# The router of eight experts with its matrices as TensorE weights and its logits turned afterwards

### What is the reference?

```python
feat = jnp.mean(x, axis=0)                      # x has a leading axis of one
w = jax.nn.softmax(feat @ Wr + br, axis=-1)     # 8 experts
h = jnp.einsum('bfd,edh->bfeh', x, W1) + b1
h = jax.nn.relu(_bn(h, g1, be1, m1, v1))
h = jnp.einsum('bfeh,ehk->bfek', h, W2) + b2
h = jax.nn.relu(_bn(h, g2, be2, m2, v2))
y = jnp.einsum('bfeh,ehd->bfed', h, Wo) + bo
return jnp.einsum('bfed,fe->bfd', y, w)
```

### What was edited?

The router's matrix becomes the weights (two feature halves of 16 columns, high and low), and the rows' high and low parts move past it: four products of 512 columns give the logits as 16 partitions by 512. A new ScalarE copy brings them from PSUM to SBUF (logitT), and four transposes on TensorE, one expert later and between its first and second layers, turn them to 128 rows by 16. The low part of the rows now also meets the low part of the matrix. Softmax on VectorE and the exponential on ScalarE move from expert 3 to expert 4. TensorE increments a semaphore of its own (logits_go) ahead of the transposes. In the first group VectorE forms the second expert's low part ahead of the softmax, ScalarE takes the exponential behind the second expert's activation, and the turn of the gates stands behind the second layer of expert 0 instead of ahead of it. The turned logits lie in bank 0 of p_f, the logits by row in bank 1.

```diff
--- before.py
+++ after.py
@@ -1836,7 +1836,9 @@
         p_h = [[m.ps(f"h{l}_{k}", [P, G]) for k in range(KT)] for l in range(2)]
         p_y = m.ps("y", [P, TPG, D])
         p_f = m.ps("f", [P, KT, G])
-        p_logit = p_f[:, 0, 0:TPG * 2 * NE].rearrange("p (j e) -> p j e", j=TPG)
+        p_logitT = p_f[0:2 * NE, 0, :]
+        p_logit = p_f[:, 1, 0:TPG * 2 * NE].rearrange("p (j e) -> p j e", j=TPG)
+        logitT = m.sb("logitT", [2 * NE, G], F32)
         p_gateT = p_f[0:BANDS, 1, :]
 
         raw_in = [m.sem(f"raw_in{r}") for r in range(4)]
@@ -1853,6 +1855,8 @@
         h_low = [m.sem(f"h_low{l}") for l in range(2)]
         softmax_in, normed_w = m.sem("softmax_in"), m.sem("normed_w")
         softmax_lo, zeroed = m.sem("softmax_lo"), m.sem("zeroed")
+        logitT_mm, logitT_done = m.sem("logitT_mm"), m.sem("logitT_done")
+        logits_go = m.sem("logits_go")
         SOFTMAX = 8
         ACC = 1 + NE
         order = [(l, step - l) for step in range(NE + LAYERS - 1) for l in range(LAYERS)
@@ -1921,13 +1925,18 @@
                 def route(g, u):
 
                     pe.wait_ge(f_low, KT * (g + 1))
+                    for k in range(KT):
+                        for part in (f_hi, f_lo):
+                            ins = pe.matmul(p_logitT, wr2[:, k, :], part[u][:, k, :],
+                                            start=(k == 0 and part is f_hi), stop=(k == KT - 1 and part is f_lo))
+                    ins.then_inc(logitT_mm, 1)
+
+                def turn_logits(g):
+                    pe.wait_ge(logitT_done, g + 1)
+                    pe.sem_inc(logits_go, 1)
                     for j in range(TPG):
-                        for k in range(KT):
-                            t = slice(j * P, (j + 1) * P)
-                            pe.matmul(p_logit[:, j, :], f_hi[u][:, k, t], wr2[:, k, :],
-                                      start=(k == 0), stop=False, skip_group_check=True)
-                            ins = pe.matmul(p_logit[:, j, 0:NE], f_lo[u][:, k, t], wr2[:, k, 0:NE],
-                                            start=False, stop=(k == KT - 1), skip_group_check=True)
+                        ins = pe.transpose(p_logit[:, j, :], logitT[:, j * P:(j + 1) * P],
+                                           keep["ident"][0:2 * NE, 0:2 * NE])
                     ins.then_inc(logit_mm, 1)
 
                 def turn_gates(g, u):
@@ -1996,8 +2005,9 @@
                 pe.wait_ge(prep, 2)
                 route(0, 0)
                 layer1(0, 0, 1)
+                turn_logits(0)
+                layer2(0, 0)
                 turn_gates(0, 0)
-                layer2(0, 0)
 
                 def group(g, u, i, more):
                     tiles = TPG if more else LAST_TILES
@@ -2008,6 +2018,8 @@
                             layer1(g + 1, 1 - u, e + 2 - NE)
                         if e == 0:
                             biases(g, tiles)
+                        if more and e == 4:
+                            turn_logits(g + 1)
                         if e < NE - 1:
                             layer2(g, e + 1, tiles)
                         elif more:
@@ -2035,6 +2047,10 @@
                     wait(act, h_mm[0], KT * NE * (g - 1))
                     for k in range(KT):
                         act.activation(f_hi[u][:, k, :], p_f[:, k, :], ACT.Copy).then_inc(f_high, 1)
+
+                def take_logits(g):
+                    act.wait_ge(logitT_mm, g + 1)
+                    act.activation(logitT[:, :], p_logitT, ACT.Copy).then_inc(logitT_done, 1)
 
                 def exponent(g, u):
                     act.wait_ge(softmax, SOFTMAX * g + 2)
@@ -2072,9 +2088,10 @@
                 act.wait_ge(prep, 1)
                 layer(0, 0, 0)
                 high_weights(3)
-                exponent(0, 0)
+                take_logits(0)
                 layer(0, 0, 1)
                 high_weights(4)
+                exponent(0, 0)
                 take_gates(0)
                 layer(1, 0, 0)
                 high_weights(5)
@@ -2096,6 +2113,8 @@
                         if more and e == 2:
                             take_f(g + 1, 1 - u)
                         if more and e == 3:
+                            take_logits(g + 1)
+                        if more and e == 4:
                             exponent(g + 1, 1 - u)
                         if more and e == 5:
                             take_gates(g + 1)
@@ -2207,9 +2226,9 @@
 
                 low_weights(2)
                 low(0, 0, 0)
+                low(0, 0, 1)
                 softmax_a(0)
                 softmax_b(0, 0)
-                low(0, 0, 1)
                 low_weights(3)
                 low_weights(4)
                 low(1, 0, 0)
@@ -2236,7 +2255,7 @@
                             norm(g + 1, 1 - u, i if u == 0 else i + 1)
                         if more and e == 2:
                             low_f(g + 1, 1 - u)
-                        if more and e == 3:
+                        if more and e == 4:
                             softmax_a(g + 1)
                             softmax_b(g + 1, 1 - u)
```

### Where does the old version spend its time?

The page is one execution under the profiler, slowest core; times in us unless marked ns, Lnnn a source line. Parts: engine busy times, 40 slices in busy tenths (PEclk is TensorE's granted clock), DMA queues, the critical chain, the costliest instruction groups (busy, mean ns, idle before and its releaser), DMA issues. The chain is left out here.

```text
span 4250.5 us, 74134 instructions
## 1 busy us (share of the span) xinstructions
PE 3943.1 (93%) x21542; PEld 3101.9 (73%) x21543; DVE 2693.5 (63%) x6459; ACT 1963.3 (46%) x3120; POOL 1641.8 (39%) x1585
## 2 busy tenths in 40 slices
PE   0689799999999999799999779999999999999999
PEld 0355466676667766577778668888888888888888
DVE  8555556666666666577777666656565656565655
ACT  5443332322332222232223256666666666666666
POOL 2577577777777777566666300000000000000000
PEclk9999999999999999899999989999999999999999
DMA  7666444444444444355555420000000000000000
GB/s 253 206 202 207 153 129 128 129 134 130 139 130 130 128 130 126 121 164 157 167 158 168 130 71 26 11 20 10 17 14 15 15 15 15 14 17 10 20 10 18
DMA packets 250455, 407.44 MB, mean 96 GB/s; under 512 B 43176, under 2 KB 185840, under 8 KB 250224
## 3 DMA queue, kind: packets, MB, share of 16 engines
q0 software_dynamic: 75072, 205.10, 16.6%
q1 hardware_dynamic: 172304, 195.76, 14.4%
q10 hardware_dynamic: 2848, 4.19, 0.3%
HBM read 326.01 MB, written 78.91 MB: 95 GB/s over the span
## 5 line engine op out<-in xcount | busy, mean ns | idle before, releaser
L632 POOL DMA_INDIRECT mix_msg<-xn_pairs,mix_edge_b x900 | 934.3, 1038 | 302.8 <-issue 281.7
L2190 DVE TENSOR_TENSOR moe_act_lo<-moe_act,moe_act_hi 128x512 fp32r<-128x512 f32 (+1 forms) x800 | 540.3, 683 | 510.6 <-ACT moe_act_hi L2058 508.2
L2058 ACT ACTIVATE moe_act<-moe_ps_h,moe_shift,moe_scale 128x512 f32<-128x512 f32 (+1 forms) x800 | 619.3, 774 | 391.7 <-PE moe_ps_h L1909 351.7
L2058 ACT ACTIVATE moe_act_hi<-moe_ps_h,moe_shift,moe_scale 128x512 fp32r<-128x512 f32 (+1 forms) x800 | 611.6, 764 | 0.0
L1334 POOL DMA_INDIRECT gru_msg<-xn_pairs,gru_edge x412 | 425.2, 1032 | 237.8 <-issue 211.1
L1909 PE MATMUL moe_ps_y<-moe_w_hi,moe_act_hi 128*128 128x256 f32 x1568 | 440.7, 281 | 6.1 <-DVE moe_x L2196 3.3
L1909 PE MATMUL moe_ps_y<-moe_w_lo,moe_act_hi 128*128 128x256 f32 x1568 | 437.8, 279 | 0.0
L1909 PE MATMUL moe_ps_y<-moe_w_hi,moe_act_lo 128*128 128x256 f32 x1568 | 437.4, 279 | 0.0
L2203 DVE SCALAR_TENSOR_TENSOR moe_x<-moe_ps_y,moe_gate,moe_x 128x256 f32<-128x256 f32 x784 | 325.5, 477 | 127.1 <-PE moe_ps_y L1909 127.0
L666 PE MATMUL mix_ps_seg<-mix_msg,mix_hot 128*128 128x272 f16 x1360 | 324.6, 280 | 43.4 <-DVE mix_hot L1019 24.8
L823 PE MATMUL mix_ps_pc<-mix_w,mix_h 128*128 128x256 f32 x1600 | 358.0, 379 | 0.5 <-issue 0.3
(11 more groups left out here) (245 smaller groups left out, 7750.9 us busy)
## 6 DMA issues: line engine op xcount, KB each, us to landing
mix_msg<-xn_pairs,mix_edge_b POOLq DMA_INDIRECT x900
xn_turned<-mix_xT SPq DMA_DIRECT2D x26, 512.0 KB, 4.0
mix_xT<-xn_turned SPq DMA_DIRECT2D x26, 512.0 KB
mix_xn<-xn_rows SPq DMA_DIRECT2D x25, 512.0 KB, 4.3
gru_xT<-xn_turned SPq DMA_DIRECT2D x25, 512.0 KB, 3.7
gru_raw<-in_x SPq DMA_DIRECT2D x25, 512.0 KB, 4.7
gru_raw<-mid_rows SPq DMA_DIRECT2D x25, 512.0 KB, 5.7
all_rows<-gru_raw SPq DMA_DIRECT2D x25, 512.0 KB, 3.4
```

The costliest lines, as they stand in the source:

```text
L632: pool.indirect_dma_start(msg[c.place][:, k, 0:2 * D], None, d["pairs"], bass.IndirectOffsetOnAxis(edge[c.u][:, c.q, 0, k:k + 1], 0)).then ...
L2058: ins = act.activation(t[:, b, 0:tiles * P], p_h[l][b][:, 0:tiles * P], ACT.Relu, scale=scale[:, l, c:c + 1], bias=shift[:, l, c:c + 1])
L2190: dve.tensor_tensor(act_lo[l][e % 2][:, b, 0:tiles * P], act_f[l][:, b, 0:tiles * P], act_hi[l][e % 2][:, b, 0:tiles * P].bitcast(F32), AL ...
```

### What were the times without the change?

| what | value |
|---|---|
| median of 3 runs | 4251.01 us (4250.54 to 4254.87) |
| profiled execution | 4252.35 us, span 4250.5 us |
| TensorE matmul busy | 3943.1 us, 93% of the span |
| VectorE busy | 2693.5 us, 63% |
| ScalarE busy | 1963.3 us, 46% |
| sixteen router products a group, L1927 and L1929 | 400 matmuls, mean 246 and 252 ns |

### What did the forecast say?

TensorE was taken to bound the experts' stage; 8 to 10.5 us saved over 25 groups, less the first group's loss, left 7 to 9.5 us. Taking the upper half gave 4242.3 us, within 4237 to 4249.

### Did it help?

Run time went up by 0.59%.

The changed kernel took 4278.9 us (median of 6 runs, 4272.24 to 4283.13) beside 4252.15 us for the kernel before in the same comparison (6 runs, 4250.54 to 4257.4). The ratio is 1.0059, with a 95% interval of 1.0046 to 1.0072: slower, by about 27 us, where 4242.3 us was forecast.

The account below looks back on a forecast made before the run.

Parts of the forecast that it names:

- The strongest way to the other side: TensorE, every group: increment or first transpose drains it, 0.48 us each, 12 in 25, ending about 4254 us; slower: chance 0.06.
- The saving of the router: Router on TensorE: 1.36 to 1.46 us instead of 1.78, saving 0.32 to 0.42 us per group, 8 to 10.5 in 25.
- the slower restart and the increment: TensorE behind the logits' transposes: 0.08 us for the next product's slower restart, 0.05 us allowed for the extra queue increment.
- The first group: Start of the experts' stage: later softmax with a 1.28 us table load; gates' turn may delay TensorE 1 to 2 us, once.
- the one that was foretold: First group, turn of the gates: may keep TensorE waiting for 1 to 2 us, once.

### Why was the prediction wrong?

The prediction said that the router would save 0.32 to 0.42 us per group, 8 to 10.5 us in all, that the first group would lose 1 to 2 us once, and that the kernel would end at 4242.3 us. It took 4278.9 us beside 4252.15.

**The main cause: the loop's TensorE code came to lie where it has to be fetched again in every turn.** The change takes instructions out ahead of the loop over pairs of groups, so the loop starts 45 instructions earlier. In each of the 10 turns behind a return nine blocks of 16.4 KB of instructions are fetched where none was, and TensorE waits at the head of the loop. A turn of two groups takes 144.2 us; with 64 idle increments of a semaphore put ahead, so that the same changed loop lies 64 instructions later, it takes 141.8 us, and no block is fetched. That is 2.35 us a turn, 23.5 us in 10. With that shift the changed kernel ran at 0.9997 (0.9988 to 1.0007) of the kernel before instead of 1.0059; with the loop shifted by 256 instructions, one block, the stalls stayed; and the kernel before, shifted by 120 instructions with nothing of the change in it, lost 21.4 us in this stage (some 3.4 us of it, by an estimate, to two stretches of 3.4 us at half the clock behind a stall) and fetched nine blocks a turn as well. That the fetch is what TensorE waits for is read from the two coming together: the three kernels with the packets have the stalls, the two without have none. The step that failed is the sum's silence on this: every term was the duration of an operation, and none was for where the code lies. The strongest way to the other side was sought in the increment or the first transpose draining TensorE by 0.48 us per group; that did not happen, as the gap ahead of the transposes is 0.10 us over the usual pace.

The Trainium skill, Runtime: NRT & Kernel Launch, section Instruction fetch mechanics, states that instructions come in blocks of 16 KiB, that TensorE has 128 KiB for them, and that a taken branch to a page outside the current window of two pages stalls until that page is fetched. The 128 KiB are eight blocks: an estimate from the page has a loop that touches seven blocks stay, with the next one fetched ahead, and one that touches eight drive itself out. The runs agree on the size of a packet (16.4 KB) and on a stall behind the branch, and the nine packets a turn are what the estimate gives for eight blocks and one ahead; that eight are held is not measured by itself. On the window of two pages the measurement differs: the kernel before returns over 1,727 instructions, nearly seven blocks, ten times with no packet at all.

**The saving of the router was right in kind, a little high in size.** Four products took 0.94 us (0.93 foretold), four transposes 0.34 us (0.30 to 0.40). What the transposes cost at their two seams was 0.21 us, where 0.13 us was allowed for the slower restart and the increment. Measured from group to group the saving is 0.31 us (71.18 to 70.87), and about 7.5 us over the 23 groups between the first and the last stretch, taken with the loop where it doesn't stall.

**The first group was mis-sized: 5.1 us, not 1 to 2.** It took 48.70 us from its turn to the next, where it took 43.58 before. (The sum took off only 1 us for it at either end; with 2 us its lower end is 6 and not 7 us.) In the changed kernel TensorE's timeline of that group shows three waits:

```profile
2499.75 0.47 PE L1913 MATMUL moe_ps_h<-moe_f_hi,moe_w_hi 128*128 128x512 f32 x1 [0.69 <-ACT moe_act_hi L2074]
...
2507.57 0.64 PE L1945 MATMUL moe_ps_f<-keep_ident,moe_bands 128*96 128x128 f32 x4 [1.44 <-DVE moe_bands L2203]
...
2516.69 0.36 PE L1913 MATMUL moe_ps_y<-moe_w_hi,moe_act_hi 128*128 128x256 f32 x1 [2.00 <-DVE moe_x L2215]
```

The middle one, for the gates, is the one that was foretold. At the first, the shorter router ends before ScalarE has written the activations of expert 0, and TensorE waits for them. The last, for the summed biases, was 0.77 us before:

```profile
2507.77 0.35 PE L1909 MATMUL moe_ps_y<-moe_w_hi,moe_act_hi 128*128 128x256 f32 x1 [0.77 <-DVE moe_x L2196]
```

Together they are 3.2 us longer than the waits at these places before (0.13 us at the gates, none at the first). Right behind them the granted clock falls to its lower level, 1.2 GHz, for 3.4 us, as the window of this stretch shows; by an estimate this costs half of that, 1.7 us:

```profile
2517.40:2520.80 3.40, 3.40 (x19) 3.40 (x18) 2.48 (x4) 1.51 (x3) 0.00 (x0) 0.50 0.31 77
```

No run put the first group's order back by itself, so this split is read from the trace and not shown by an experiment.

**The sum as it came out.** In the experts' stage, from the first turn to the end: 23.5 us lost at the returns and 5.1 us in the first group, 7.5 us saved in the others and 0.3 us in the last stretch, 20.8 us in all; the two profiles differ by 20.95 us there (1766.33 and 1787.28). With the stalls taken away, the same sum leaves about 2 us of gain (1764.25 us with the loop 64 instructions later, against 1766.33). So the 7 to 9.5 us of the forecast would not have come even then, because the first group takes most of the routers' saving back. A further 5.3 us of the profiled difference lie ahead of the stage (first turn at 2489.56 us instead of 2484.22). VectorE's first work of the stage comes at 2474.5 us in the kernel before and at 2480.0 us in the changed one, but at 2481.3 us in the kernel before with its loop shifted, where nothing of the change is present; in the two shifted changed kernels it is 2480.5 and 2482.7 us. So such a difference arises without the change, and whether the change has any part in these 5.3 us stays open.

### What carries over to other kernels?

When an edit changes how many instructions an engine has ahead of a long loop or in it, look at the instruction queue's packets in one turn of the loop before trusting a difference of some tenths of a per cent: here the loop's place was worth 23.5 us, three times what the edit saved in its operations. Compare variants with the loop at a place where it takes no packets, for a few idle instructions ahead of the loop can make or unmake such a loss. And where work that filled a start-up is shortened or put behind something else, follow the waits through that first pass, because a wait can be followed by a stretch at the lower clock, as here 3.4 us of it behind waits of 1.44 and 2.00 us.

### What did the runs show of the hardware that was not expected?

- A loop of 1,727 TensorE instructions ran for ten returns without one instruction packet, and the same loop 120 instructions later took nine packets of about 16.4 KB in each turn. The packets are spread over the turn, but the stall (about 2.35 us a turn in the changed kernel, 1.7 to 1.9 us in most turns of that shifted one) stands at its head. In one turn of the changed kernel it showed as 1.50 and 0.25 us of idle time within about 5 us, with slower starts of the products around them.
- Increments of a semaphore on TensorE are not free: 256 of them put 29.7 us before the first turn (39.2 instead of 9.5 us), 120 of them 8.8 us, while 64 added 0.3 us (9.8 instead of 9.5), being hidden behind the wait for VectorE.
- Four transposes with 16 moving columns took 0.34 us (4208.25 to 4208.59), four with 128 moving columns 0.36 us in the same kernel (2568.09 to 2568.45): the moving columns made little difference to them.
